# Attention and expert block: one transfer each for sums and reciprocals, modulation read in place, other order tables

## The chip, the cores and the metric

The kernel runs on one core of a Trainium2 chip. The metric is the device time of one execution in microseconds (us), lower is better. Five engines work in parallel and meet at semaphores: TensorE (PE) multiplies matrices, VectorE (DVE), ScalarE (ACT) and GpSimd (POOL) do elementwise work, and SyncE (SP) issues all DMA transfers, one after the other. An instruction that waits holds up everything behind it on its own engine.

## The reference

The input is `x`, 32 batches of 512 tokens by 256 features, and one condition row `c` per batch. Six rows per batch come from `mod = silu(c) @ wmod`: shifts, scales and gates.

```python
h = layernorm(x) * (1 + ca) + sa
q, k, v = split(h @ w_qkv.T + b_qkv)              # 16 heads of 16
scores = q @ k.T / 4 + (-(i - j) for j <= i, else -1e30)
x = x + ga * ((softmax(scores) @ v) @ w_out.T + b_out)
h = layernorm(x) * (1 + cb) + sb
p = softmax(h @ gate_W.T)                         # 8 experts
cnt[e] = (number of p > 0.3 if e == 1, the rest of the 8 if e == 0, else 0)
x = x + gb * ((sum over e of cnt[e] * p[e] * (h @ expert_W[e].T)) @ out_W.T)
```

`ga` and `gb` are first moved away from zero (at least 0.25 in size). Only experts 0 and 1 ever get a weight, so the kernel multiplies their matrices with `out_W` once at the start.

## The kernel before

The work of one batch spans about four rounds, and one round (`i` in the code) works on several batches at once: while the scores of batch `i` are taken, batch `i+1` gets its projections and row maxima, batch `i+2` its first statistics, and batches `i-1` and `i-2` go through the output projection, the second normalisation, the gate and the experts. There are 36 rounds, -2 to 33; in the middle ones all of this goes on.

A round has 16 slots, one for each head. In slot `t` the PE takes the scores of head `t` of batch `i` in three groups (`score`, lines L628 and L633) and beside them, in the other half of its rows, a head of the row maxima eight slots away (`row_score`, L644 and L648). ACT takes the exponential of each score group (`exp`, L714), DVE reduces each group of the other kind to maxima (`maxima`, L906). The PE may not overwrite a bank before ACT or DVE has read it. This repeating part is the same in every slot. All else is side work, and five tables, one per engine, say in which slot and at which of four places in it each piece stands, and for which batch (`PE_AT`, `ACT_AT`, `DVE_AT`, `POOL_AT`, `SP_AT`; `play` reads them). An engine works through its own list strictly in order and waits wherever a semaphore is not there yet. For POOL and SP, which have no repeating part, the tables set an order and nothing else.

The side work that the change and the prediction touch:

- Maxima to scores. Heads go in four groups of four (group 0 to 3). When the maxima of a group are reduced, `rmax` (DVE) folds them, `mt` (PE, L586) turns them, `negm` (ACT, L754) negates them, and `load_aug` (SP, L411, two DMAs) puts them into a row of the query tile `qs`. The PE may not begin the scores of the group, in slot 0, 4, 8 or 12, until both have landed. For group 2 the last maxima fall into slot 3, and the scores begin in slot 8.
- Projections. `qk` (PE) makes queries and keys, `qk_hi` and `qk_lo` (ACT, DVE) split them into two halves of 16 bits, `store_qk` (SP, L387 and L389) writes them to memory, `load_stack` (SP, L403 and L404, four DMAs for a group) reads them back in the layout of the scores.
- Sums. `pv` (PE, L679 and L685) weighs the values, `ou` (ACT, L768) evicts the result of a group, which holds 16 rows of sums and one row of denominators per head; `store_ou` (SP, L419) writes it to `ou_d` in memory. When all four groups are there, `load_z` (SP, L424) reads the denominators into `zc`, `invert` (DVE, L918) takes their reciprocals `zr`, `store_rz` (SP, L437) writes them to `rz_d`, `load_o` (SP, L431) reads the sums into `oc`, and `load_rz` (SP, L443) reads the reciprocals, each repeated over the 16 rows of its head, into `rz`. `om` (POOL, L1041) multiplies the two, one half of the channels at a time; `oh` and `ol` (ACT, DVE) split the product, and `out` (PE) projects it.
- Modulation. At the start `modT` gets the four modulation columns of all batches in SBUF. For each batch SP copies four numbers per partition from `modT` to `mod_a` (L379) and four to `mod_c` (L461); `hf_a`, `hh_a`, `hf_c`, `hh_c` (ACT, L723 and L730) take scale and bias from these copies. `load_a` (L375) waits for the `hh_a` of the batch before it may overwrite `mod_a`, and SP stands still until then.

SP's list runs almost a round ahead in its numbers: what its table calls the end of round `i` happens beside the first half of the PE's round `i+1`. In the order of time, the stretch that matters runs: `load_a` with `mod_a`, `store_res`, `load_stack` 3, `load_aug` 1, `store_ou` 2 and 3, `store_qk` 0, `load_c`, `load_z`, `store_qk` 1, `load_ga`, `load_o` twice, `store_rz`, `load_gb`, `load_stack` 0, `load_aug` 2, `load_rz` with `mod_c` between its two halves.

Of the kernel before, what the change touches and what calls it, by code (L numbers as in the profile page):

```python
# [63 lines left out]
DVE_AT = {
    0: [(0, "ot", 1, -2), (3, "bn_c", 0, -2)],
    1: [(0, "bn_c", 1, -2), (3, "bn_c", 2, -2)],
    2: [(0, "bn_c", 3, -2), (2, "ag_c", 0, -2)],
    3: [(2, "qk_lo", 0, 1)],
    4: [(0, "qk_lo", 1, 1), (3, "bn_a", 0, 2)],
    5: [(0, "rmax", 2, 0), (1, "invert", 0, -1)],  # L70
    6: [(2, "gate_max", 0, -2)],
    7: [(0, "gate_rest", 0, -2), (2, "zs", 0, -2), (3, "qk_lo", 2, 1), (3, "rmax", 3, 0)],
    8: [(2, "bn_a", 1, 2), (3, "bn_a", 2, 2)],
    9: [(1, "bn_a", 3, 2), (3, "qk_lo", 3, 1)],
# [5 lines left out]
}  # L80
POOL_AT = {
    0: [(0, "x1", 1, -1)],
    1: [(0, "spread", 2, 1), (0, "hl_a", 0, 2)],
    2: [(0, "hl_a", 1, 2), (0, "norm_c", 0, -1)],
    3: [(0, "hl_c", 0, -1)],
    5: [(0, "spread", 3, 1), (0, "hl_c", 1, -1)],
    9: [(0, "xg", 0, 0)],
    10: [(0, "om", 0, 0)],
    11: [(0, "om", 1, 0), (0, "finish", 0, -1)],
    13: [(0, "finish", 1, -1), (0, "spread", 0, 2), (0, "norm_a", 0, 3)],  # L90
    14: [(0, "x1", 0, 0)],
    15: [(0, "spread", 1, 2)],
}
SP_AT = {
    0: [(0, "load_aug", 2, 0), (0, "load_rz", 0, -1), (0, "load_modc", 0, -1), (0, "load_rz", 1, -1)],
    1: [(0, "store_qk", 2, 1), (0, "load_stack", 1, 1), (0, "load_aug", 3, 0), (0, "store_ou", 0, 0)],
    2: [(0, "store_qk", 3, 1), (0, "load_stack", 2, 1), (0, "store_ou", 1, 0)],
    3: [(0, "load_aug", 0, 1), (0, "load_a", 0, 3), (0, "store_res", 0, -2)],
    4: [(0, "load_stack", 3, 1)],
    5: [(0, "load_aug", 1, 1)],  # L100
    6: [(0, "store_ou", 2, 0)],
    7: [(0, "store_ou", 3, 0)],
    9: [(0, "store_qk", 0, 2), (0, "load_c", 0, 0)],
    10: [(0, "load_z", 0, 0), (0, "store_qk", 1, 2)],
    12: [(0, "load_ga", 0, 0), (0, "load_o", 0, 0), (0, "load_o", 1, 0), (0, "store_rz", 0, 0)],
    13: [(0, "load_gb", 0, -1)],
    15: [(0, "load_stack", 0, 2)],
# [1012 lines left out]
```

## Time and profile before

| what | us |
|---|---|
| three runs, median (lowest to highest) | 1740.07 (1736.43 to 1743.45) |
| the profiled execution | 1738.57 |
| its span, first to last instruction | 1736.6 |
| PE busy in the span | 1574.8 (91%) |
| DVE, ACT, POOL busy | 1335.8, 1180.5, 805.3 |
| granted PE clock, mean | 0.965 |

Shares are means over a start, 29 like rounds and an end. In a round a busy PE is one whose matmuls overlap in the pipeline, and their ends are modelled, so the waits of the PE say more than its busy share. SP's issues are not counted as busy at all; they have their own rows.

### The profile page before, as it was taken

To read this page: it belongs to the slowest core of one execution; us is meant where nothing else is said; L and a number is where in the kernel's file an instruction comes from. 1 tells how busy PE (TensorE), PEld (TensorE's weight loads), DVE (VectorE), ACT (ScalarE), POOL (GpSimd) and SP (SyncE) were. 2 spreads that over 40 slices of the span, in tenths; PEclk is the share of its full clock that TensorE was granted. 3 is DMA by queue.
4 is the path that set the end of the run, shared out by engine and by line. 5 is a ranking of instruction groups with operands and counts; after the bars stand their busy time and mean duration, and the time that the engine had idled before them with its cause. 6 is when DMAs were issued, how large, how long until landed. Compare 5 with 4: busy or idle time off the path is not lost.

```text
span 1736.6 us, 56545 instructions
## 1 busy us (share of the span) xinstructions
PE 1574.8 (91%) x21456; PEld 908.1 (52%) x21456; DVE 1335.8 (77%) x3072; ACT 1180.5 (68%) x2466; POOL 805.3 (46%) x871
## 2 busy tenths in 40 slices
PE   5788999999999999999999999999999999999875
PEld 4355555555555555555555555555555555555542
DVE  4677887887878787887888887787888878888732
ACT  1276777777767677777777776776777767777661
POOL 1113544455534455544455554444555445455345
PEclk8699999999999999999999999999999999999996
DMA  3234455444445444345544434454444554444431
GB/s 124 80 110 139 155 158 156 152 140 137 132 141 167 152 133 147 116 149 158 164 157 133 144 122 146 158 162 143 144 141 122 154 158 155 148 142 135 134 105 45
DMA packets 212052, 241.23 MB, mean 139 GB/s; under 512 B 33246, under 2 KB 158118, under 8 KB 211782
## 3 DMA queue, kind: packets, MB, share of 16 engines
q1 hardware_dynamic: 211788, 237.62, 43.6%
q8 instruction: 177, 2.90, 0.7%
q14 instruction: 87, 0.71, 0.1%
HBM read 135.06 MB, written 101.81 MB: 136 GB/s over the span
## 4 chain that ended last, share of the span: by engine, by line
PE 52%; DMA 15%; SPq 12%; ACT 8%; issue 6%; DVE 6%; POOL 2%; POOLq 0%; ACTq 0%; DVEq 0%
PE ps L534 21%; PE ps L633 10%; DMA zc<-ou_d 6%; ACT prob L714 6%; PE ps L628 5%; PE ps L679 5%; PE ps L685 5%; DMA ou_d<-ou 3%; DMA qs<-negm 3%; SPq L404 3%; SPq L411 3%; PE ps L648 2%; DVE mxp L906 2%; SPq L403 2%; ACT hh_a L730 2%
## 5 line engine op out<-in xcount | busy, mean ns | idle before, releaser
L906 DVE TENSOR_REDUCE mxp<-ps 128x4 f32<-128x512 f32 (+1 forms) x1536 | 870.3, 597 | 270.5 <-PE ps L648 261.2
L714 ACT ACTIVATE prob<-ps 128x512 f32<-128x512 f32 (+1 forms) x1536 | 760.4, 528 | 267.2 <-PE ps L633 260.2
L633 PE MATMUL ps<-qs,kz 50*128 50x128 f16 (+2 forms) x3584 | 470.0, 242 | 25.2 <-DVE mxp L906 21.1
L648 PE MATMUL ps<-kz,qs 49*128 49x128 f16 (+1 forms) x4096 | 477.0, 234 | 2.9 <-DVE mxp L906 2.9
L633 PEld LDWEIGHTS ps<-qs,kz 50*128 50x128 f16 x3584 | 263.1, 95 | 241.5 <-ACT prob L714 143.5
L648 PEld LDWEIGHTS ps<-kz,qs 49*128 49x128 f16 x4096 | 276.8, 95 | 9.5 <-DVE mxp L906 5.1
L628 PE MATMUL ps<-mk 64*128 64x256 bf16 x1024 | 199.9, 275 | 76.9 <-DMA qs<-negm 38.9
L685 PE MATMUL ps<-prob,va 128*32 128x384 f32 (+2 forms) x3072 | 237.8, 381 | 0.0
L644 PE MATMUL ps<-mk 64*128 64x256 bf16 x1024 | 202.7, 279 | 6.2 <-DMA kz<-qk_d 4.5
L679 PE MATMUL ps<-prob,va 128*32 128x128 f32 x4096 | 204.6, 283 | 0.0
L1041 POOL TENSOR_TENSOR om<-oc,rz 128x512 f32<-128x512 f32 x64 | 81.4, 1272 | 208.4 <-DMA rz<-rz_d 200.4
L1063 POOL TENSOR_TENSOR zg<-zs,gb_bc 128x512 f32<-128x512 f32 x64 | 82.2, 1284 | 204.7 <-DVE zs L852 204.7
L628 PEld LDWEIGHTS ps<-mk 64*128 64x128 bf16 x1024 | 62.4, 94 | 201.3 <-issue 79.5
L1047 POOL TENSOR_TENSOR xg<-xc,ga_bc 128x1024 f32<-128x1024 f32 x32 | 75.2, 2350 | 137.7 <-issue 126.0
L1024 POOL TENSOR_TENSOR hl_c<-hf_c,hh_c 128x512 f16<-128x512 f32 x64 | 74.2, 1159 | 109.5 <-ACT hh_c L730 109.5
L741 ACT ACTIVATE qk_st<-ps,bqk 128x512 f16<-128x512 f32 x128 | 87.3, 682 | 55.2 <-PE ps L534 54.5
L679 PEld LDWEIGHTS ps<-prob,va 128*32 128x32 f32 x4096 | 88.1, 108 | 61.9 <-issue 21.3
L1024 POOL TENSOR_TENSOR hl_a<-hf_a,hh_a 128x512 f16<-128x512 f32 x64 | 74.3, 1161 | 74.5 <-ACT hh_a L730 71.6
L1055 POOL TENSOR_TENSOR x<-ot,xg 128x512 f32<-128x512 f32 x64 | 81.4, 1273 | 54.9 <-DVE ot L846 54.7
L534 PE MATMUL ps<-moe_hi,hh_c 128*128 128x512 f16 x256 | 103.8, 405 | 0.0
L838 DVE SCALAR_TENSOR_TENSOR qk_st<-ps,bqk,qk_st 128x512 f16<-128x512 f32 x128 | 95.4, 746 | 10.1 <-ACT qk_st L741 8.4
L534 PE MATMUL ps<-moe_hi,hl_c 128*128 128x512 f16 x256 | 102.9, 402 | 0.0
(116 smaller groups left out, 2911.5 us busy)
## 6 DMA issues: line engine op xcount, KB each, us to landing
qk_d<-qk_st SPq DMA_DIRECT2D x128, 256.0 KB, 2.4
ou_d<-ou SPq DMA_DIRECT2D x128, 256.0 KB, 2.2
qs<-qk_d SPq DMA_DIRECT2D x256, 96.0 KB, 2.8
kz<-qk_d SPq DMA_DIRECT2D x256, 96.0 KB, 3.0
xa<-in_L_attn_x SPq DMA_DIRECT2D x32, 512.0 KB, 3.8
qk_d<-qk_st SPq DMA_DIRECT2D x128, 128.0 KB, 3.1
xc<-in_L_attn_x SPq DMA_DIRECT2D x32, 512.0 KB, 4.0
oc<-ou_d SPq DMA_DIRECT2D x64, 256.0 KB
```

The source lines that it names most:

```text
L534: x_ = mm(dst, a, b, start=(n == 0), stop=(n == len(pairs) - 1))
L628: x_ = mm(bank.rearrange("p (t k) -> p t k", t=QT)[:, :, HALF * m:HALF * m + HALF], mask_key(2 + m)[half], EYE[half].rearrange("p (t k) -> ...
L633: x_ = mm(bank[:, col:col + w * P], kz[rows, h // 2, kt * P:(kt + 1) * P], qs[rows, h // 2, qt * P:(qt + w) * P], start=(n > 0), stop=(n > ...
L644: x_ = mm(bank.rearrange("p (t k) -> p t k", t=QT)[:, :, HALF * m:HALF * m + HALF], mask_key(m)[half], EYE[half].rearrange("p (t k) -> p t ...
L648: x_ = mm(bank[:, col * P:(col + w) * P], qs[rows, h // 2, qt * P:(qt + 1) * P], kz[rows, h // 2, kt * P:(kt + w) * P], start=(n > 0), sto ...
L679: x_ = mm(ps[32 * j:32 * j + 32, PVB, kt * P:(kt + 1) * P], va[:, kt, h, :], prob[:, h % 8, kt * P:(kt + 1) * P], start=(kt == 0), stop=(k ...
L685: x_ = mm(ps[32 * j:32 * j + 32, PVB, (kt + 1) * P:S], va[:, kt, h, :], prob[:, h % 8, PCOL[kt]:PCOL[kt] + w], start=False, stop=(kt == LA ...
L714: nc.scalar.activation(prob[:, h % 8, at:at + w], ps[:, ST + n, 0:w], ACT.Exp, scale=1.0 / FS).then_inc(s["exp_done"], 1)
L741: nc.scalar.activation(qk_st[:, k, 0, :], ps[:, MISC + BANK["qk", n], :], ACT.Identity, bias=bqk[:, 2 * k + n // 2:2 * k + n // 2 + 1]).th ...
L838: v.scalar_tensor_tensor(qk_st[:, kk, 1, :], ps[:, MISC + BANK["qk", n], :], bqk[:, 2 * kk + n // 2:2 * kk + n // 2 + 1], qk_st[:, kk, 0, ...
L906: v.tensor_reduce(mxp[:, g % 2, at, first:first + apart * (BLOCKS[n] - 1) + 1:apart], bank.rearrange("p (m k) -> p m k", k=P), AX.X, ALU.m ...
L1024: q.tensor_tensor(hl[:, n, :], hf[:, n, :], hh[:, n, :], ALU.subtract).then_inc(s[hl_sem], 1)
```

## The change

`load_o` becomes one DMA for all 16 heads. Its source is ordered by row within the head first and head second, so that partition `p` of `oc` holds row `p // 8` of heads `2 * (p % 8)` and `2 * (p % 8) + 1`: an even head in the first half of the free dimension and the odd one in the second. `load_rz` becomes one DMA in the same order. Each had been two DMAs of 8 heads. The two semaphores of each become one, so `om` of either half now waits for the whole of both. The output weights and the value bias are permuted to fit: at the start DVE writes a permuted copy `wo_p` of `w_out`, in two instructions, and the PE turns that copy, behind a new semaphore wait. `mod_a`, `mod_c` and their loads are gone: ACT's four steps take scale and bias from columns of `modT`, and `load_a` no longer waits for `hh_a`. All five tables and the choice of the PE's two side banks (`BANK`) are new numbers. The repeating part of the slots is untouched, and so is the amount of work on every engine but SP.

```diff
     5: [(1, "v", 0, 1), (1, "mt", 2, 0), (3, "pv", 3, 0), (3, "pv", 1, 0)],     # PE_AT, before
     6: [(1, "pv", 2, 0), (2, "mt", 2, 0), (2, "gate", 0, -2)],                  # PE_AT, after
...
             def load_a(b, _):
                 wait(sp, "xna_ready", b * QT)
                 sp.dma_start(xa[:], x[b].rearrange("(t p) d -> p t d", p=P)).then_inc(s["xa_loaded"], 16)
-                wait(sp, "hha_ready", b * 2)
-                sp.dma_start(mod_a[:], modT[:, b, 0:4]).then_inc(s["moda_loaded"], 16)
...
-            def load_o(b, c):
+            def load_o(b, _):
                 wait(sp, "ou_stored", (b + 1) * 64)
                 wait(sp, "om_ready", b * 2)
-                src = ou_d.rearrange("(c h r) t -> c h r t", c=DC, r=32)[c, :, 0:HD, :]
-                sp.dma_start(oc[:, c, :], src).then_inc(s[f"oc_loaded{c}"], 16)
+                src = ou_d.rearrange("(h r) t -> r h t", r=32)[0:HD]
+                sp.dma_start(oc[:].rearrange("p c t -> p (c t)"), src).then_inc(s["oc_loaded"], 16)
...
-            def load_rz(b, c):
+            def load_rz(b, _):
                 wait(sp, "rz_stored", (b + 1) * 16)
                 wait(sp, "om_ready", b * 2)
-                src = rz_d[8 * c:8 * c + 8, :].rearrange("h (o t) -> h o t", o=1).broadcast_to([8, HD, S])
-                sp.dma_start(rz[:, c, :], src).then_inc(s[f"rz_loaded{c}"], 16)
+                src = rz_d.rearrange("(o h) t -> o h t", o=1).broadcast_to([HD, H, S])
+                sp.dma_start(rz[:].rearrange("p c t -> p (c t)"), src).then_inc(s["rz_loaded"], 16)
...
-            def load_modc(b, _):
-                wait(sp, "hhc_ready", b * 2)
-                sp.dma_start(mod_c[:], modT[:, b, 4:8]).then_inc(s["modc_loaded"], 16)
...
+            pe.wait_ge(s["set_dve"], WO_P)
+            for c in range(DC):
+                for k in range(DC):
+                    x_ = turn(12 + c * 2 + k, wo_p[:, k, c * P:(c + 1) * P])
...
+            dve.wait_ge(s["ld_w"], W_LOADS * 16)
+            for u in range(DC):
+                step(v.tensor_copy(wo_p[:, u, :].rearrange("p (c r a) -> p c r a", c=DC, r=HD),
+                                   wo_nat[:, u, :].rearrange("p (a c r) -> p c r a", c=DC, r=HD)))
```

SP, the stretch around the reciprocals, before. `oc` are the sums, `rz_d<-zr` the reciprocals on their way out, `qs` and `kz` from `qk_d` the four DMAs of `load_stack` 0, `qs<-negm` the two of `load_aug` 2:

```order
L452 DMA ga_bc<-rows_d 128x512
L431 DMA oc<-ou_d 128x1x512 x2
L437 DMA rz_d<-zr 64x128
L456 DMA gb_bc<-rows_d 128x256
L403 DMA qs<-qk_d 48x2x512
L404 DMA kz<-qk_d 48x2x512
L403 DMA qs<-qk_d 48x2x512
L404 DMA kz<-qk_d 48x2x512
L411 DMA qs<-negm 1x8x128 x2
L443 DMA rz<-rz_d 128x1x512
L461 DMA mod_c<-modT 128x4
L443 DMA rz<-rz_d 128x1x512
```

The same stretch of SP in the changed kernel, with the stores of `qk` 0 ahead of it:

```order
L370 DMA qk_d<-qk_st 128x1024
L372 DMA qk_d<-qk_st 128x512
L433 DMA ga_bc<-rows_d 128x512
L418 DMA rz_d<-zr 64x128
L386 DMA qs<-qk_d 48x2x512
L387 DMA kz<-qk_d 48x2x512
L386 DMA qs<-qk_d 48x2x512
L387 DMA kz<-qk_d 48x2x512
L394 DMA qs<-negm 1x8x128 x2
L413 DMA oc<-ou_d 128x2x512
L424 DMA rz<-rz_d 128x1x1024
```

The sums are now loaded behind `load_aug` 2 instead of ahead of the reciprocals, `load_gb` has left the stretch, and both stores of the first queries and keys stand behind `load_z`.

ACT in slots 4 to 6, before. `negm` is that of group 2, `vst` an eviction of values, `prob` the exponentials (512, 512 and 256 wide in each slot):

```order
L714 ACTIVATE prob<-ps 128x256
L714 ACTIVATE prob<-ps 128x512 x2
L747 ACTIVATE vst<-ps 128x512
L754 ACTIVATE negm<-ps 16x128
L714 ACTIVATE prob<-ps 128x256
L714 ACTIVATE prob<-ps 128x512 x2
L773 ACTIVATE gexp<-gsub 128x32
```

The same stretch of ACT in the changed kernel:

```order
L695 ACTIVATE prob<-ps 128x512 x2
L695 ACTIVATE prob<-ps 128x256
L729 ACTIVATE vst<-ps 128x512
L695 ACTIVATE prob<-ps 128x512
L736 ACTIVATE negm<-ps 16x128
L750 ACTIVATE ou<-ps 128x512
L695 ACTIVATE prob<-ps 128x512
```

`negm` of group 2 has moved from slot 5, ahead of the last exponential there, to slot 6, behind the first one.

DVE around the reciprocal, before, in slot 5 (`st_a` are statistics, `mxt` is `rmax` 2, `mxp` the maxima):

```order
L906 TENSOR_REDUCE mxp<-ps 128x4 x2
L906 TENSOR_REDUCE mxp<-ps 128x2
L817 BN_STATS st_a<-xa 128x6
L912 TENSOR_REDUCE mxt<-mxp 128x16
L906 TENSOR_REDUCE mxp<-ps 128x4
L918 RECIPROCAL zr<-zc 64x128
```

The same in the changed kernel, in slot 4:

```order
L888 TENSOR_REDUCE mxp<-ps 128x4 x2
L799 BN_STATS st_a<-xa 128x6
L900 RECIPROCAL zr<-zc 64x128
L888 TENSOR_REDUCE mxp<-ps 128x2
L799 BN_STATS st_a<-xa 128x6
```

The reciprocal stands two reductions of maxima earlier, and `rmax` 2 now behind it.

## Rows read from the trace of the kernel before

**Rows 1.** DVE's reciprocals at the two ends of the like rounds; start, length, idle before.

```profile
135.67 0.94 DVE L918 RECIPROCAL zr<-zc 64x128 f32<-64x128 f32 x1 [2.58 <-DMA zc<-ou_d]
...
1605.47 0.94 DVE L918 RECIPROCAL zr<-zc 64x128 f32<-64x128 f32 x1 [1.22 <-DMA zc<-ou_d]
```

**Rows 2.** Busy time of each engine between the two, and PE's granted clock.

```profile
135.67:1605.47 1469.80, 1378.98 (x19304) 793.93 (x19308) 1190.21 (x2740) 1062.70 (x2226) 721.95 (x779) 0.98 0.47 145
```

**Rows 3.** Waits in the same stretch: us in total, times, longest.

```profile
PE ps L628 <- DMA qs<-negm: 38.9, 37, 1.8
DVE zr L918 <- DMA zc<-ou_d: 35.7, 25, 3.1
PE ps L628 <- DVE mxp L906: 28.3, 22, 2.8
```

**Rows 4.** SP's own waits in the same stretch.

```profile
SPq L379 <- ACT hh_a L730: 197.8, 28, 7.3
```

**Rows 5.** SP in one round, in order of time: start, length.

```profile
883.93 0.54 SPq L379 DMA_DIRECT2D mod_a<-modT  x1
...
889.12 0.86 SPq L419 DMA_DIRECT2D ou_d<-ou  x2
...
897.12 0.52 SPq L437 DMA_DIRECT2D rz_d<-zr  x1
...
900.21 1.37 SPq L411 DMA_DIRECT2D qs<-negm  x2
902.57 0.61 SPq L443 DMA_DIRECT2D rz<-rz_d  x1
...
903.86 0.61 SPq L443 DMA_DIRECT2D rz<-rz_d  x1
```

**Rows 6.** ACT in that round: `ou` 3, `negm` 2, `negm` 3, `oh` 0.

```profile
885.40 0.59 ACT L768 ACTIVATE ou<-ps 128x512 f32<-128x512 f32 x1
...
896.42 0.25 ACT L754 ACTIVATE negm<-ps 16x128 f16<-16x128 f32 x1
...
906.61 0.27 ACT L754 ACTIVATE negm<-ps 16x128 f16<-16x128 f32 x1 [1.07 <-PE ps L586]
...
913.20 0.71 ACT L779 ACTIVATE oh<-om,bv 128x512 f16<-128x512 f32 x1
```

**Rows 7.** PE in that round: start of slot 8, its `qk` 3, `mt` 3, slot 9.

```profile
904.23 0.28 PE L628 MATMUL ps<-mk 64*128 64x256 bf16 x1 [0.28 <-DMA qs<-negm]
...
905.00 0.39 PE L534 MATMUL ps<-hh_a,wqkv_hi 128*128 128x512 f16 x1
...
906.30 0.27 PE L586 MATMUL ps<-ident,mxt 128*16 128x128 f32 x1
...
906.63 0.27 PE L628 MATMUL ps<-mk 64*128 64x256 bf16 x1
```

**Rows 8.** The chain that ended last: two `load_aug` 2 landings, a gate.

```profile
849.64 4.85 DMA qs<-negm
...
900.93 3.25 DMA qs<-negm
...
1050.91 0.71 PE ps L534 x24
```

**Rows 9.** Two neighbouring stretches of another round; columns as in rows 2.

```profile
1411.00:1413.00 2.00, 0.86 (x19) 0.52 (x19) 2.00 (x5) 1.97 (x5) 0.00 (x0) 1.00 0.28 68
1413.00:1415.00 2.00, 1.95 (x18) 1.15 (x19) 1.51 (x4) 0.94 (x2) 0.10 (x1) 0.50 0.65 197
```

**Rows 10.** POOL in that round: the two halves of `om`.

```profile
906.37 1.27 POOL L1041 TENSOR_TENSOR om<-oc,rz 128x512 f32<-128x512 f32 x1 [5.58 <-DMA rz<-rz_d]
...
909.46 1.27 POOL L1041 TENSOR_TENSOR om<-oc,rz 128x512 f32<-128x512 f32 x1 [1.81 <-DMA rz<-rz_d]
```

**Rows 11.** A load of 512 KB: KB each, median us to landing.

```profile
xa<-in_L_attn_x SPq DMA_DIRECT2D x32, 512.0 KB, 3.8
```

**Rows 12.** The start: a DVE copy of 128 by 512.

```profile
25.90 0.69 DVE L976 COPY vst<-ps 128x512 f32<-128x512 f32 x1
```

More of the change, by code:

```diff
@@ L27 @@
 PE_AT = {
[6 rows of a table removed]
-    6: [(2, "gate", 0, -2), (3, "moe", 0, -2)],
[4 rows of a table removed]
-    11: [(2, "moe", 2, -2), (3, "moe", 3, -2)],
-    12: [(2, "pv", 0, 0), (3, "pv", 3, 0)],
-    13: [(2, "mt", 0, 1), (2, "v", 1, 1), (3, "pv", 1, 0)],
[7 rows of a table added]
+    7: [(1, "moe", 0, -2)],
[6 rows of a table added]
     14: [(2, "out", 0, -1)],
-    15: [(1, "pv", 2, 0)],
+    15: [(1, "pv", 1, 0), (1, "pv", 3, 0)],
 }
 BANK = {("ta", 0): 1, ("ta", 1): 0, ("mt", 1): 1, ("qk", 0): 1, ("qk", 1): 0, ("t2", 0): 1, ("t2", 1): 0,
-        ("mt", 2): 0, ("v", 0): 1, ("gate", 0): 0, ("qk", 2): 0, ("moe", 0): 1, ("mt", 3): 0, ("qk", 3): 1,
-        ("moe", 1): 0, ("moe", 2): 1, ("moe", 3): 0, ("mt", 0): 1, ("v", 1): 0, ("out", 0): 1, ("out", 1): 0}
+        ("mt", 2): 1, ("v", 0): 1, ("gate", 0): 0, ("qk", 2): 0, ("moe", 0): 1, ("mt", 3): 1, ("qk", 3): 1,
+        ("moe", 1): 0, ("moe", 2): 1, ("moe", 3): 0, ("mt", 0): 1, ("v", 1): 1, ("out", 0): 1, ("out", 1): 0}
@@ L62 @@
-    15: [(2, "ou", 2, 0)],
+    0: [(1, "hf_a", 1, 1), (2, "hh_a", 0, 1), (3, "hh_a", 1, 1)],
+    1: [(1, "negm", 1, 0)],
+    2: [(0, "ou", 3, -1)],
+    3: [(0, "qk_hi", 0, 1), (2, "qk_hi", 1, 1)],
+    4: [(0, "hf_c", 0, -2), (1, "hh_c", 0, -2), (3, "hf_c", 1, -2)],
+    5: [(0, "hh_c", 1, -2)],
+    6: [(0, "vst", 0, 1), (1, "negm", 2, 0), (1, "ou", 0, 0), (3, "gate_exp", 0, -2)],
+    7: [(3, "z0", 0, -2)],
+    8: [(1, "qk_hi", 2, 1), (1, "negm", 3, 0), (3, "qk_hi", 3, 1)],
+    10: [(1, "z0", 1, -2), (2, "oh", 0, -1)],
@@ L63 @@
+    11: [(2, "z0", 2, -2)],
+    12: [(0, "ou", 1, 0), (2, "oh", 1, -1), (3, "z0", 3, -2)],
+    13: [(0, "vst", 1, 1), (2, "negm", 0, 1)],
+    15: [(1, "ou", 2, 0), (3, "hf_a", 0, 2)],
 }
 DVE_AT = {
[L65 to L71, printed above, removed]
@@ L80 @@
+    6: [(3, "gate_max", 0, -2)],
+    7: [(1, "gate_rest", 0, -2)],
+    8: [(0, "zs", 0, -2), (0, "rmax", 3, 0), (2, "qk_lo", 2, 1), (3, "bn_a", 3, 2)],
+    10: [(0, "qk_lo", 3, 1), (2, "zs", 1, -2)],
+    11: [(3, "ag_a", 0, 2)],
+    12: [(1, "zs", 2, -2), (1, "ol", 0, -1), (2, "rmax", 0, 1)],
+    13: [(0, "ol", 1, -1), (3, "zs", 3, -2)],
+    14: [(2, "ot", 0, -1)],
 }
 POOL_AT = {
-    0: [(0, "x1", 1, -1)],
-    1: [(0, "spread", 2, 1), (0, "hl_a", 0, 2)],
-    2: [(0, "hl_a", 1, 2), (0, "norm_c", 0, -1)],
@@ L85 @@
[L85 to L92, printed above, removed]
+    0: [(0, "hl_a", 0, 2), (0, "hl_a", 1, 2), (0, "norm_c", 0, -1), (0, "hl_c", 0, -1), (0, "spread", 3, 1),
+        (0, "hl_c", 1, -1), (0, "xg", 0, 0), (0, "om", 0, 0), (0, "om", 1, 0), (0, "norm_a", 0, 3),
+        (0, "finish", 0, -1), (0, "finish", 1, -1)],
@@ L93 @@
+    1: [(0, "spread", 0, 2), (0, "x1", 0, 0)],
+    2: [(0, "spread", 1, 2)],
+    3: [(0, "spread", 2, 2), (0, "x1", 1, 0)],
 }
 SP_AT = {
[L95 to L107, printed above, removed]
+    0: [(0, "load_a", 0, 3), (0, "load_z", 0, 0), (0, "store_qk", 1, 2), (0, "store_qk", 0, 2), (0, "load_ga", 0, 0),
+        (0, "store_rz", 0, 0), (0, "load_stack", 0, 2), (0, "load_aug", 2, 1), (0, "load_o", 0, 0),
+        (0, "load_rz", 0, 0), (0, "load_stack", 1, 2), (0, "store_qk", 2, 2), (0, "store_ou", 0, 1),
+        (0, "load_aug", 3, 1), (0, "load_c", 0, 1), (0, "store_qk", 3, 2)],
@@ L108 @@
+    1: [(0, "store_ou", 1, 1), (0, "load_stack", 2, 2), (0, "load_aug", 0, 2), (0, "store_res", 0, -1),
+        (0, "load_gb", 0, 0), (0, "store_ou", 2, 1)],
+    2: [(0, "load_stack", 3, 2), (0, "load_aug", 1, 2), (0, "store_ou", 3, 1)],
 }
 C_LOADS, M_LOADS, W_LOADS = 2, 2, 9
-SILU, SILU_T, MOD, ROWS, OW_T, WEIGHTS, MOE = 3, 5, 9, 17, 18, 28, 32
+SILU, SILU_T, MOD, ROWS, WO_P, OW_T, WEIGHTS, MOE = 3, 5, 9, 17, 19, 20, 30, 34
 PE_SILU_T, PE_MOD, PE_TURNED, PE_MOE = 1, 2, 3, 4
@@ L366, in _ @@
                 sp.dma_start(qs[at:at + 1, :, :], qaug_d).then_inc(s["kaug_loaded"], 16)
-            wait(sp, "set_dve", MOD)
-            sp.dma_start(mod_a[:], modT[:, 0, 0:4]).then_inc(s["moda_loaded"], 16)
             wait(sp, "set_dve", ROWS)
@@ L415, in store_ou @@
                 wait(sp, "ou_ready", b * 4 + g + 1)
-                for c in range(DC):
-                    wait(sp, f"oc_loaded{c}", b * 16)
+                wait(sp, "oc_loaded", b * 16)
                 wait(sp, "zc_loaded", b * 16)
@@ L1035, in normalise @@
             def normalise(b, c):
-                wait(pool, f"oc_loaded{c}", (b + 1) * 16)
-                wait(pool, f"rz_loaded{c}", (b + 1) * 16)
+                wait(pool, "oc_loaded", (b + 1) * 16)
+                wait(pool, "rz_loaded", (b + 1) * 16)
                 wait(pool, "oh_ready", b * 2)
```

53 lines of the change are left out of this document (23 added, 30 removed), and 31 rows, old and new, of tables (ACT_AT, DVE_AT, PE_AT).

## The prediction

> **What bounds the kernel now.** I read the busy table of the like rounds first, then the waits of the PE in them, then one round in order of time on SP, ACT and PE. The 32 reciprocals mark the rounds: from the one at 135.67 to the one at 1605.47 there are 29 periods, so a round takes 1469.80 / 29 = 50.68 us [rows 1]. In that stretch the PE is busy 1378.98 us, far more than DVE (1190.21) and ACT (1062.70), so the PE's own list is what a round is made of, and what can still go is the 1469.80 - 1378.98 = 90.8 us, 3.1 a round, in which it stands [rows 2]. The waits say for what: 38.9 us for the transfer of the negated maxima (`qs<-negm`, `load_aug`), 28.3 at the first matmul of a slot for DVE's maxima [rows 3], and 23.6 for all else.
>
> Both named waits begin at SP. `negm` 2 is done at 896.42 + 0.25 = 896.67, but SP issues its transfer only at 900.21, 3.5 us later, because it first sends off the sums, the reciprocals, `load_gb` and `load_stack` 0; the second of the two lands 3.25 us after 900.93, and slot 8 of the PE begins at 904.23 behind it [rows 5 to 8]. The other one: `ou` 3 is evicted at 885.40 + 0.59 = 885.99, but SP's stores of the sums begin at 889.12, 3.1 us later, since SP stood at `mod_a` until 883.93 and then had seven issues to make first [rows 5, 6]. So the denominators come late to DVE, which waits 35.7 us for them in all, and the maxima behind the reciprocal are late for the PE [rows 3]. The 197.8 us for which SP stands at `mod_a` [rows 4] are the root of it: nothing needs those four numbers then, but all of SP's list hangs behind them.
>
> A wait costs more than its length. In the round of 1403 the PE is busy 0.86 of 2 us, and in the next 2 us its granted clock is 0.50, the lower of the two levels [rows 9]. Over the 29 rounds the mean is 0.98 [rows 2]; time at the lower level does half the work, so 0.02 x 1469.80 = 29 us are lost there (22 to 37, as 0.98 is rounded).
>
> **The change part by part.** Modulation in place. SP loses two issues a round and the stand at `mod_a`; ACT reads the same four columns, a partition's scalar each, from another tile. I take no cost for it on ACT: it is idle for a quarter of the stretch [rows 2]. A gain there has no ground, since it ran when its turn came.
>
> The wait for the negated maxima, 38.9 us. SP's new list has neither the sums nor `load_gb` ahead of `load_aug` 2, only the reciprocals and `load_stack` 0. So SP is likely to stand there when `negm` 2 ends. But `mt` and `negm` of group 2 have moved about a slot later, to slot 6. From the start of `mt` to that of `negm` it is 906.61 - 906.30 = 0.31, `negm` takes 0.27, and from the first issue to the landing it is 0.72 + 3.25 = 3.97: 4.55 us in all [rows 5 to 8]. What the PE has left to do ahead of slot 8 from there: `mt` with the third group of slot 6, 906.63 - 906.30 = 0.33; the gate, 0.71; slot 7 with 905.00 - 904.23 = 0.77 for its first two groups and 0.22 for the third; `moe` 0 and `qk` 2, six full matmuls each, 906.30 - 905.00 = 1.30: 4.63 us [rows 7, 8]. The two are equal. With the longer landing, 4.85 [rows 8], the PE waits 4.55 + 1.60 - 4.63 = 1.5 us; with a shorter one, not at all. I take 0.2 us a round, nearest to the shorter row, since less now goes off just ahead of it: 6 us of the 38.9 stay (0 to 45).
>
> The wait for maxima, 28.3 us. `ou` 3 stands a little earlier in ACT's list, and SP, which no longer stands at `mod_a`, is free when it ends: up to 3.1 us sooner. DVE takes the reciprocal two reductions earlier, which gives back about 1. DVE's wait was 35.7 / 29 = 1.2 us a round, so 2 us of gain clear it on the mean. I leave 6 of the 28.3 (0 to 28).
>
> The other 23.6 us, in slots where DVE or ACT is briefly the later one: the new lists spread this otherwise (slot 0 of DVE now holds four statistics, slot 7 fewer steps). I take it as unchanged; bounds are 0 and twice that.
>
> One transfer each. Two issues fewer on SP (0.61 each [rows 5]). `om` now waits for the whole of sums and reciprocals, where before its first half began at 906.37 and the second at 909.46 [rows 10]. The halves of 256 KB took 3.2 us (902.57 + 0.61 to 906.37) and 5.0 (903.86 + 0.61 to 909.46) from issue to use [rows 5, 10]. A row of 512 KB in another place has 3.8 [rows 11]. I take 5 for the pair of loads: they are issued until about 1.4 us ahead of slot 8, so `om` begins 3.6 after it, against 906.37 - 904.23 = 2.1 before. `oh` begins at 913.20, 5.6 us after the end of the first `om` [rows 6, 10], so 1.5 later is covered: nothing. At 10 us, twice the slower half, it would be 0.9 late (26 us over 29 rounds).
>
> The Trainium skill says in "Perfetto Trace Analysis", DMA Optimizations, that splitting transfers lets some start sooner, which speaks against the merge; the 3.1 us between the two halves of `om` are such a start. By that rule alone the merge costs 3.1 us once, at the end of the kernel where nothing covers it, and the time would be 3 us above mine.
>
> The start. DVE copies 128 by 256 twice more, on its chain, and the PE turns four blocks behind that. A copy of 128 by 512 took 0.69 [rows 12], so two of half the size take 0.35 to 0.69 each, and the PE and two semaphores come to about as much: 2 us (0 to 3).
>
> The sum. The profiled execution took 1738.57 us. Off: 38.9 - 6 = 32.9 and 28.3 - 6 = 22.3, together 55.2 us, 61% of the PE's standing time. Of the 29 us of lower clock half come back: 15 (0 to 29). On: 2 at the start. 1738.57 - 55.2 - 15 + 2 = 1670.4. The median of the runs shown, 1740.07, is 1.5 above that execution, so I predict 1672; a round would take about 48.3 us.
>
> **The rivals.**
>
> Slower: the wait at slot 8 grows. `mt` 2 has been put where path and cover are equal, and `load_stack` 0 stands right ahead. If every landing is like the longer row, the wait is 1.5 a round instead of 0.2: +38 us. A wait of that size is what drops the clock: then the 15 us don't come back, and 2 us at half the clock cost 1.0 more in each round: +29. 1672 + 38 + 15 + 29 = 1754. It decides from about 1.1 us of wait with the drop of clock. For it: the landing of 4.85 is in this trace. Against it: that was behind the halves of the sums.
>
> Half of it: the merged loads or the denominators are late. At 10 us for the pair `om` is 0.9 late in each round, ACT stands at `oh`, and the exponentials behind it: 1672 + 26 = 1698. For it: 1 MB goes off at once. Against it: 512 KB in 3.8 us.
>
> No change: the loads are no faster, and the waits only move to other slots, where DVE has little to spare (1190.21 / 29 = 41 of 50.7 us a round are work [rows 2]). Then 1740. Against it: SP's stand at `mod_a` has really no successor in the list.
>
> More: all named waits go, and the clock stays up: 1672 - 12 - 14 = 1646. The Trainium skill gives a ground for it in "DMA: Bandwidth & Descriptors", Why a DMA increments its semaphore by 16 and not by 1: a transfer is spread over as many engines, up to 16, as divide the outermost dimension of both sides. By that rule the old halves, eight heads outermost, ran on 8 engines, ahead of `load_aug`, whose eight rows use the same ones, and the new loads, 16 rows outermost, use 16. That 256 KB took 5.0 us where 512 KB have 3.8 agrees with it.
>
> **How the numbers follow.** Forecast 1672, 0.48, for itself from 1655 to 1688; half of it 1698, 0.18; more 1646, 0.12; no change 1740, 0.08; slower 1754, 0.14. About 0.5% (9 us) is what a measurement of this kernel tells from no change. Faster holds the forecast, the half and the more: 0.78; same 0.08; slower 0.14. A range from 1630 to 1742 leaves out the slower case and the tails of the more.
>
> **What would show it.** Right: a round of about 48.3 us; the PE's wait for `qs<-negm` in the like rounds below 15 us; SP's issue of `load_aug` 2 within 0.3 us of the end of `negm` 2; stores of `ou` 3 within 0.5 of its eviction; a mean clock of 0.99. Wrong: a PE that stands as long as before at slot 8, at `rz<-rz_d` behind `oh`, or for maxima in slots 0, 7 or 11. The forecast fails as a whole if PE's standing time in 29 rounds is still above 80 us.

## The result, and the profile after it

The changed kernel takes 1655.82 us (median of 8 runs, 1653.63 to 1658.09), the kernel before, on the same chip, 1738.57 (8 runs, 1733.56 to 1743.45). The ratio is 0.9525, 95% interval 0.9509 to 0.9541: 83 us off, where 66 to 68 were forecast.

The busy table of the 29 like rounds, from reciprocal to reciprocal as in [rows 1], changed kernel (stretch; its length; busy us of PE, weight loads, DVE, ACT, POOL; granted clock; DMA share; GB/s):

```profile
135.73:1522.92 1387.19, 1345.18 (x19316) 800.43 (x19312) 1188.77 (x2742) 1055.82 (x2225) 735.48 (x776) 1.00 0.53 154
```

Against [rows 2] the 29 rounds are 82.6 us shorter, 47.83 us each instead of 50.68; what lies around them is the same (1653.9 - 1387.19 = 266.7 us, 266.8 before). PE stands for 1387.19 - 1345.18 = 42.0 us instead of 90.8, 48.8 less, and is busy for 33.8 us less with the same matmuls. So there are two gains.

The waits of PE, then of SP, in that stretch (us in total, times, longest):

```profile
PE ps L608 <- DVE mxp L888: 24.4, 33, 0.8
PE ps L613 <- DVE mxp L888: 8.2, 33, 0.7
PE ps L613 <- ACT prob L695: 5.6, 28, 0.2
PE ps L608 <- DMA qs<-negm: 0.2, 1, 0.2
...
SPq L394 <- ACT negm L736: 192.1, 80, 4.2
```

The 38.9 us for `qs<-negm` of [rows 3] are gone (0.2), and so is DVE's wait for the denominators. SP's stand for `hh_a` [rows 4] is gone too; SP now stands 192.1 us for `negm` itself, which means that it is there when `negm` ends. But 24.4 us of waits for maxima are left of 28.3.

One round of the changed kernel in order of time (start, length, idle before), in pieces from SP, ACT, PE and POOL:

```profile
891.21 0.60 ACT L750 ACTIVATE ou<-ps 128x512 f32<-128x512 f32 x1 [0.19 <-PE ps L665]
892.24 0.37 SPq L401 DMA_DIRECT2D ou_d<-ou  x1
...
904.78 0.28 PE L566 MATMUL ps<-ident,mxt 128*16 128x128 f32 x1
905.09 0.27 ACT L736 ACTIVATE negm<-ps 16x128 f16<-16x128 f32 x1 [0.19 <-PE ps L566]
905.38 1.38 SPq L394 DMA_DIRECT2D qs<-negm  x2
906.86 0.60 SPq L413 DMA_DIRECT2D oc<-ou_d  x1
907.55 0.57 SPq L424 DMA_DIRECT2D rz<-rz_d  x1
909.57 0.27 PE L608 MATMUL ps<-mk 64*128 64x256 bf16 x1
...
914.52 2.50 POOL L1028 TENSOR_TENSOR om<-oc,rz 128x512 f32<-128x512 f32 x2 [8.00 <-DMA rz<-rz_d]
...
918.35 0.73 ACT L761 ACTIVATE oh<-om,bv 128x512 f16<-128x512 f32 x1
```

`negm` 2 ends at 905.36 and SP issues at 905.38; before, 3.5 us lay between them [rows 5, 6]. Slot 8 begins at 909.57 without a wait, 4.79 us after `mt` 2. `ou` 3 ends at 891.81 and its store begins 0.43 us later, not 3.1. Of the chain that ended last PE now makes up 74%; before, it was 52%, with 15% for DMA and 12% for SP's issues. Before, then in the changed kernel:

```profile
PE 52%; DMA 15%; SPq 12%; ACT 8%; issue 6%; DVE 6%; POOL 2%; POOLq 0%; ACTq 0%; DVEq 0%
```

```profile
PE 74%; DVE 12%; issue 7%; ACT 4%; DMA 2%; POOL 1%; SPq 0%; POOLq 0%; DVEq 0%; ACTq 0%
```

### The profile page after: what moved, and what is told of

Same layout as the page of the kernel before. It is cut to its first block, busy times and chain, and to the rows that moved or that the text cites. A ratio compares the mean times of both kernels' runs of the same rounds, so it can differ in the third digit from the quotient of the medians.

```text
span 1653.9 us, 56230 instructions
## 1 busy us (share of the span) xinstructions
PE 1542.5 (93%) x21456; PEld 917.8 (55%) x21456; DVE 1334.4 (81%) x3074; ACT 1173.4 (71%) x2466; POOL 820.5 (50%) x871
## 4 chain that ended last, share of the span: by engine, by line
PE 74%; DVE 12%; issue 7%; ACT 4%; DMA 2%; POOL 1%; SPq 0%; POOLq 0%; DVEq 0%; ACTq 0%
PE ps L514 29%; PE ps L613 13%; PE ps L665 8%; PE ps L659 7%; PE ps L608 6%; DVE mxp L888 5%; PE ps L628 4%; DVE st_c L799 2%; PE ps L537 2%; DVE ve_c L813 2%; ACT prob L695 2%; PE ps L624 1%; PE ps L566 1%; ACT oh L761 1%; ACT z L743 1%
## 5 line engine op out<-in xcount | busy, mean ns | idle before, releaser
L888 DVE TENSOR_REDUCE mxp<-ps 128x4 f32<-128x512 f32 (+1 forms) x1536 | 879.7, 596 | 203.6 <-PE ps L628 195.1
L608 PE MATMUL ps<-mk 64*128 64x256 bf16 x1024 | 196.8, 272 | 31.3 <-DVE mxp L888 26.3
L659 PE MATMUL ps<-prob,va 128*32 128x128 f32 x4096 | 208.5, 281 | 0.0
L624 PE MATMUL ps<-mk 64*128 64x256 bf16 x1024 | 200.4, 276 | 7.5 <-DMA kz<-qk_d 5.6
L659 PEld LDWEIGHTS ps<-prob,va 128*32 128x32 f32 x4096 | 95.8, 108 | 80.2 <-issue 39.7
L998 POOL TENSOR_TENSOR rs_a<-ve_a,neg_half 128x4 f32<-128x4 f32 x32 | 32.7, 1020 | 196.7 <-DVE nm_a L814 196.7
L514 PE MATMUL ps<-hh_a,wqkv_hi 128*128 128x512 f16 x256 | 99.3, 388 | 0.0
L514 PE MATMUL ps<-moe_lo,hh_c 128*128 128x512 f16 x256 | 99.2, 388 | 0.0
```

The lines of the kernel that those rows point to most:

```text
L514: x_ = mm(dst, a, b, start=(n == 0), stop=(n == len(pairs) - 1))
L608: x_ = mm(bank.rearrange("p (t k) -> p t k", t=QT)[:, :, HALF * m:HALF * m + HALF], mask_key(2 + m)[half], EYE[half].rearrange("p (t k) -> ...
L624: x_ = mm(bank.rearrange("p (t k) -> p t k", t=QT)[:, :, HALF * m:HALF * m + HALF], mask_key(m)[half], EYE[half].rearrange("p (t k) -> p t ...
L659: x_ = mm(ps[32 * j:32 * j + 32, PVB, kt * P:(kt + 1) * P], va[:, kt, h, :], prob[:, h % 8, kt * P:(kt + 1) * P], start=(kt == 0), stop=(k ...
L888: v.tensor_reduce(mxp[:, g % 2, at, first:first + apart * (BLOCKS[n] - 1) + 1:apart], bank.rearrange("p (m k) -> p m k", k=P), AX.X, ALU.m ...
```

## The experiments

The change has three parts: modulation in place, merged loads, new tables. The first question is which of them pays. Each run is given against the kernel before on its own chip.

### Modulation in place alone (mod_only)

```
-    0: [..., (0, "load_rz", 0, -1), (0, "load_modc", 0, -1), (0, "load_rz", 1, -1)],
+    0: [..., (0, "load_rz", 0, -1), (0, "load_rz", 1, -1)],
-                wait(sp, "hha_ready", b * 2)
-                sp.dma_start(mod_a[:], modT[:, b, 0:4]).then_inc(s["moda_loaded"], 16)
```

ACT reads `modT` as in the changed kernel; all else is as before.

> The kernel before with one part of the change: ACT reads the modulation in modT, the 64 small loads and SP's stand at mod_a are gone; tables and transfers as before. Theory A (the stand of SP at mod_a is the root of both named waits): the stores of the sums of group 3 go off 3.1 us sooner, the 28.3 us of waits for maxima fall to about 6 and a part of the 38.9 us for the negated maxima goes, about 1700 us. Theory B (the place of the steps in the lists is what counts): SP still has sums, reciprocals and load_gb ahead of load_aug 2, and the reciprocal stands where it stood, so at most 10 us go: 1730 us. Theory C (the halves of sums and reciprocals are slow transfers ahead of load_aug 2): no gain, 1738 us.

Measured: 1684.8 us, ratio 0.9718 (0.9678 to 0.9758). More than half of the gain, about 47 us, comes with this part alone, more than any theory gave it. The waits behind it fell less than theory A had it: PE still stands 17.7 us for maxima, where 6 were expected, and DVE 23.7 us for the denominators, of 35.7. Waits of PE and DVE in its 29 rounds:

```profile
PE ps L618 <- DVE mxp L898: 17.7, 18, 2.1
PE ps L618 <- DMA qs<-negm: 11.4, 15, 1.6
...
DVE zr L910 <- DMA zc<-ou_d: 23.7, 21, 2.3
```

### Merged loads alone (merge_only)

```
-            def load_o(b, c):   # and load_rz, for c in 0, 1
+            def load_o(b, _):   # sums and reciprocals in one transfer each
```

> The kernel before with one part of the change: sums and reciprocals in one transfer each, weights permuted to fit; modulation copies and tables as before (the second entries of the two loads are dropped). Theory C: load_aug 2 lands sooner, the 38.9 us of the PE's wait for it fall to about half, 1715 us, and the wait of om shrinks. Theories A and B: SP is two issues shorter, the stand stays; 1730 to 1738 us, and om's first half begins later than before.

Measured: 1731.49 us, ratio 1.0003 (0.9977 to 1.0028): nothing. SP still stands for `hh_a`, and the wait for `negm` falls from 38.9 us to 31.9 only, not to half. The rows are SP's and PE's waits in its 29 rounds:

```profile
SPq L381 <- ACT hh_a L733: 197.6, 28, 7.3
...
PE ps L631 <- DMA qs<-negm: 31.9, 27, 1.9
PE ps L631 <- DVE mxp L909: 27.6, 25, 2.1
```

### Both parts, under the tables of before (old_tables)

```
 PE_AT, ACT_AT, DVE_AT, POOL_AT, SP_AT: as before, without load_modc and the second load_o and load_rz
```

> Both structural parts of the change, with the tables of the kernel before. Theory A: 1690 us, as the stand is gone and SP has four issues fewer. Theory C: 1700 us. Theory B: 1725 us or more, since the order is the old one; most of the gain of 83 us is then that of the tables.

Measured: 1681.37 us, ratio 0.9682 (0.9634 to 0.973). That is 3 us below `mod_only`, less than the runs of either kernel differ among themselves, so the merge shows no gain here either. Its rounds, and three neighbouring stretches of one of them (columns as above):

```profile
136.10:1545.93 1409.83, 1367.58 (x19347) 792.33 (x19349) 1190.62 (x2741) 1056.52 (x2229) 720.74 (x779) 0.99 0.51 152
...
478.10:480.10 2.00, 0.02 (x4) 0.00 (x0) 1.26 (x2) 0.42 (x3) 0.00 (x0) 0.96 0.90 219
480.10:482.10 2.00, 1.62 (x24) 1.17 (x25) 1.10 (x3) 0.58 (x2) 1.18 (x1) 0.50 0.36 92
482.10:484.10 2.00, 2.00 (x28) 1.05 (x26) 1.89 (x8) 1.01 (x4) 1.17 (x1) 0.50 0.79 207
```

PE stands here for 1409.83 - 1367.58 = 42.3 us, as long as in the changed kernel, but its rounds together take 22.6 us more, and nearly all of that is busy time. Its longest wait is 2.4 us, that of the changed kernel 0.8: after the one at 478 the granted clock is at its lower level for some 6 us.

### New tables alone (tables_only)

```
-PE_AT ... SP_AT of before
+PE_AT ... SP_AT of the changed kernel, with load_modc and the second load_o and load_rz put in
```

> The new tables alone: SP copies the modulation again (load_a with its wait and mod_a, mod_c between the halves of the reciprocals) and loads sums and reciprocals in two halves each, behind load_aug 2 as the new order has it. Theory B: 1665 us or less, nearly the whole gain. Theory A: in the new order load_a stands where hh_a has long been done, so the stand is gone here too; also about 1665 us, and the waits of SP at mod_a fall from 197.8 us to under 20. Theory C: 1700 us, with om late for oh, since the halves are slow.

Measured: 1655.16 us, ratio 0.9547 (0.9518 to 0.9577): the whole gain, with the copies and the halves kept. PE waits in its rounds:

```profile
PE ps L616 <- DVE mxp L894: 23.4, 31, 0.8
...
PE ps L616 <- DMA qs<-negm: 0.9, 2, 0.7
```

So there are two ways to be rid of SP's stand, and what they gain doesn't add up: in the new order SP comes to the copy when `hh_a` is done, and the wait never arises. Under the new tables the two parts of structure are worth nothing that can be measured.

### Is it the stand? (mod_stand, old_late_a, old_later_a, stand_new)

`mod_stand` puts only the wait back into `mod_only`, without the copy:

```
                 sp.dma_start(xa[:], ...).then_inc(s["xa_loaded"], 16)
+                wait(sp, "hha_ready", b * 2)
```

> The kernel with the modulation read in place under the old tables (1684.8 us), and in load_a, behind x's transfer, SyncE again waits for hh_a as it did ahead of the copy; no copy is issued. Theory A (the stand with the queue behind it is what costs): SyncE shows about 200 us at that wait, PE's wait for qs<-negm rises from 11 to 30 us or more, and the time goes back to 1720 to 1735 us. Rival C (the copies' own issues and transfers, 0.5 us twice a round, are what cost): the time stays at 1685 within 8 us.

Measured: 1729.11 us, ratio 0.9974 (0.9953 to 0.9994). The wait alone costs 44 us, nearly the whole gain of `mod_only`; for the copies' own issues and transfers some 4.5 us are left (1 to 8 by the interval). The forecast of 30 us or more for `negm` was too high, though: it is 16.2, and the maxima take the larger part. Waits of SP, PE and DVE in the rounds:

```profile
SPq L456 <- ACT hh_a L722: 188.9, 27, 7.0
...
PE ps L619 <- DVE mxp L899: 34.7, 27, 2.4
PE ps L624 <- DVE mxp L899: 18.0, 17, 1.8
PE ps L619 <- DMA qs<-negm: 16.2, 29, 1.7
...
DVE zr L911 <- DMA zc<-ou_d: 41.2, 27, 2.6
```

The opposite try, moving `load_a` out of the way in the kernel before, failed twice. First behind `store_ou` 3:

```
-    3: [(0, "load_aug", 0, 1), (0, "load_a", 0, 3), (0, "store_res", 0, -2)],
+    3: [(0, "load_aug", 0, 1), (0, "store_res", 0, -2)],
-    7: [(0, "store_ou", 3, 0)],
+    7: [(0, "store_ou", 3, 0), (0, "load_a", 0, 3)],
```

> The kernel before, its modulation copies, split loads and all other tables kept; only load_a (the next x and its modulation copy) stands later in SyncE's table, behind store_ou 3 of slot 7 in place of slot 3, when hh_a has long been computed. Theory A (what costs in the old order is that SyncE stands for hh_a with the whole queue behind it): the stand of 6.8 us a round goes and the time falls as with the modulation read in place, to 1680 to 1695 us. Rival C (the gain of reading the modulation in place came from the two transfers and their waits that went, not from the stand): about 1733 us, no change.

Measured: 1724.83 us, ratio 0.9967 (0.9941 to 0.9993). Neither theory had this. The stand is gone and the wait for `negm` with it, but `zc` is now queued behind `load_a`, and PE's wait moves to the maxima behind DVE's reciprocal:

```profile
PE ps L628 <- DVE mxp L906: 59.1, 31, 3.9
PE ps L628 <- DMA qs<-negm: 3.0, 3, 1.5
...
DVE zr L918 <- DMA zc<-ou_d: 64.8, 30, 4.1
```

Then behind `load_z`, in slot 10:

```
-    10: [(0, "load_z", 0, 0), (0, "store_qk", 1, 2)],
+    10: [(0, "load_z", 0, 0), (0, "store_qk", 1, 2), (0, "load_a", 0, 3)],
```

> The kernel before with load_a moved further back, behind load_z and store_qk 1 of slot 10, so that neither the stand for hh_a nor load_a's own two issues stand ahead of the load of the sums' row (zc). Behind slot 7 the stand and PE's wait for qs<-negm went (38.9 to 3.0 us in 29 rounds), but VectorE stood 64.8 us for zc and PE 59.1 us for the maxima. If zc behind load_a's issues and its 512 KB was what took the gain: VectorE's stand for zc falls to 20 to 36 us, PE's for the maxima to 30 or less, and the time to 1680 to 1700 us. If the stand never was what costs in the old order (rival C): 1720 us or more again, with the wait somewhere else.

Measured: 1849.89 us, ratio 1.0657 (1.0602 to 1.0711). I had not looked at when `x` itself is needed. In the rounds DVE's wait for `zc` is gone, but it stands for `xa`:

```profile
DVE st_a L817 <- DMA xa<-in_L_attn_x: 129.4, 28, 5.7
...
PE ps L586 <- DVE mxt L912: 110.7, 28, 5.1
```

Neither place is good in the old order; these two runs tell nothing against the stand, and nothing for it.

`stand_new` makes SP stand in the new order: `tables_only`, with `load_a` five steps earlier, ahead of `load_gb`, `store_ou` 2, `load_stack` 3, `load_aug` 1 and `store_ou` 3. So that the first batches are loaded, SP's list also begins one round earlier.

```
-    0: [(0, "load_a", 0, 3), (0, "load_z", 0, 0), ...
-        (0, "load_gb", 0, 0), (0, "store_ou", 2, 1)],
+    0: [(0, "load_z", 0, 0), ...
+        (0, "load_a", 0, 4), (0, "load_gb", 0, 0), (0, "store_ou", 2, 1)],
```

> The new tables with the old structure (modulation copied by transfers, two transfers each for sums and reciprocals; 1655.2 us), and in SyncE's table load_a moved three entries earlier, ahead of load_gb, store_ou 2 and load_stack 3, so that SyncE stands again for hh_a, about 6 us in each round. Theory A (the stand as such is what costs, wherever it is): some 1.6 us a round as in the old order, about 1700 us. Theory B (a stand costs only by the transfer queued behind it that has the least time to spare; behind this one stand loads that are needed 8 us later): the stand shows in SyncE's waits with 150 to 200 us, and the time stays within 5 us of 1655.

Measured: 1663.05 us, ratio 0.96 (0.9567 to 0.9632), 7.9 us above `tables_only`. SP's stand there:

```profile
SPq L367 <- ACT hh_a L718: 159.7, 28, 8.9
```

Some 160 us of stand cost 8 us here, a little more than theory B allowed, where 189 cost 44 in `mod_stand`. So the length of a stand doesn't give its price. In `mod_stand` the load of the denominators and `negm` wait behind it, and DVE stands 41.2 us for the first; in `stand_new` DVE stands 5.9.

### The place of the large load (o_first)

```
-        (0, "store_rz", 0, 0), (0, "load_stack", 0, 2), (0, "load_aug", 2, 1), (0, "load_o", 0, 0),
+        (0, "store_rz", 0, 0), (0, "load_o", 0, 0), (0, "load_stack", 0, 2), (0, "load_aug", 2, 1),
```

> The changed kernel with the load of the sums (load_o) ahead of load_stack 0 and load_aug 2 in SyncE's queue, where SyncE otherwise stands for negm 2: the sums' transfer starts some 4 us sooner, as the split would also have let it. If the start of the sums' transfer bounds anything: om starts sooner and the time falls by 5 us or more. If the reciprocals' transfer comes last anyway, or om has slack: om does not move or moves for nothing, and the time stays at 1655 within 4 us. If the large transfer holds up aug 2 behind it: PE waits for qs<-negm again, over 10 us in all, and the time rises.

Measured: 1681.13 us, ratio 0.971 (0.967 to 0.9751), 25 us worse than the changed kernel. PE waits in its rounds:

```profile
PE ps L608 <- DVE mxp L888: 23.9, 32, 0.8
PE ps L608 <- DMA qs<-negm: 12.0, 12, 2.1
PE ps L608 <- DMA kz<-qk_d: 9.0, 6, 1.9
```

The third expectation holds: 512 KB sent off ahead of `load_stack` 0 and `load_aug` 2 make both of them late. For `load_aug` 2 it is the landing that comes late and not the issue, as SP still stands 192.6 us for `negm`. The 21.0 us of DMA waits are nearly the whole of the loss. So the margin at slot 8 is real and small, and having the large load behind it is part of what the new order does well.

### The 0.8 us that are left (agc_1_2, agc_1_3, agc_split)

In each round of the changed kernel PE waits 0.81 us at slot 2. DVE, POOL and PE there, in order of time:

```profile
888.84 2.29 POOL L1011 TENSOR_TENSOR hl_a<-hf_a,hh_a 128x512 f16<-128x512 f32 x2 [1.57 <-ACT hh_a L711]
889.60 0.37 DVE L810 BATCH_NORM_AGGREGATE mv_c<-st_c 128x2 f32<-128x6 f32 x4
890.00 1.15 DVE L813 TENSOR_SCALAR ve_c<-mv_c 128x4 f32<-128x4 f32 x1
891.06 0.16 DVE L814 TENSOR_SCALAR nm_c<-mv_c 128x4 f32<-128x4 f32 x1
891.13 1.01 DVE L888 TENSOR_REDUCE mxp<-ps 128x4 f32<-128x512 f32 x2
891.96 0.27 PE L608 MATMUL ps<-mk 64*128 64x256 bf16 x1 [0.81 <-DVE mxp L888]
```

`ve_c` is four numbers per partition and takes 1.15 us; `nm_c`, of the same shape behind it, 0.16. It begins as the second `hl_a` has begun and ends with it, 0.01 to 0.03 us behind it in 28 of the 29 rounds. In the kernel before, nearly every `ve_c` began 0.03 us ahead of the end of an `hl_a`, and took 0.17:

```profile
L831 DVE TENSOR_SCALAR ve_c<-mv_c x32: 170/171/333, 172.3 to 1711.7; 128x4 f32<-128x4 f32 x32
```
To test what that costs, `ag_c`, which issues `mv_c`, `ve_c` and `nm_c`, is moved by one place, and by two:

```
-    1: [(1, "ag_c", 0, -2)],
+    1: [(2, "ag_c", 0, -2)],     # agc_1_2; agc_1_3: (3, "ag_c", 0, -2)
```

> The changed kernel with one number altered: VectorE's aggregation step ag_c stands one place later in slot 1, so that the small ve_c operation no longer falls under GpSimd's hl_a subtraction. Theory P (VectorE's small operation is held up while GpSimd's runs): ve_c falls from 1.14 us back to about 0.17 us, the tensor engine's wait of 0.81 us at slot 2 goes, 29 rounds give 20 to 24 us, so about 1632 to 1636 us. Rival Q (VectorE is simply late there, whatever stands in front of the maximum): ve_c may shorten but the wait only moves to the next slot, and the time stays at 1655 within 4 us.

> The changed kernel with ag_c moved two places later in slot 1, to the end of the slot. Theory P: ve_c is as clear of hl_a as one place later, so the gain is the same, about 1632 to 1636 us, unless xn_c comes too late for the transposes at slot 4 (then some of it is lost there). Rival Q: the wait moves with ag_c to the maximum of slot 3, the time stays at 1655 within 4 us.

Measured: 1635.59 us (ratio 0.9442, 0.9416 to 0.9469) and 1630.07 us (0.941, 0.9384 to 0.9436). `ve_c` in the changed kernel, and then in the two (shortest, median and longest of 32, in ns):

```profile
L813 DVE TENSOR_SCALAR ve_c<-mv_c x32: 170/1143/1149, 170.7 to 1628.9; 128x4 f32<-128x4 f32 x32
```

```profile
L813 DVE TENSOR_SCALAR ve_c<-mv_c x32: 170/545/751, 172.4 to 1609.8; 128x4 f32<-128x4 f32 x32
```

```profile
L813 DVE TENSOR_SCALAR ve_c<-mv_c x32: 170/180/397, 171.5 to 1601.5; 128x4 f32<-128x4 f32 x32
```

The less of it lies under `hl_a`, the shorter it is, and PE's wait goes rather than moves; waits and rounds in the last one:

```profile
PE ps L613 <- DVE mxp L888: 8.2, 33, 0.7
PE ps L613 <- ACT prob L695: 5.6, 28, 0.2
PE ps L608 <- DVE mxp L888: 1.3, 4, 0.5
```

```profile
135.49:1497.30 1361.81, 1343.21 (x19316) 799.21 (x19312) 1162.39 (x2742) 1052.78 (x2225) 735.39 (x776) 1.00 0.54 157
```

Theory P has the mechanism right, with one miss: it held one place to be enough, and there `ve_c` still takes 0.55 us, a part of it under `hl_a`. `agc_1_3` beats both kernels: 26 us below the changed one, PE standing 18.6 us in 29 rounds.

`agc_split` is the same edit on `tables_only`, to see whether the structure's worth had been hidden under that wait:

```
-    1: [(1, "ag_c", 0, -2)],
+    1: [(3, "ag_c", 0, -2)],
```

> New tables with the old structure (modulation copied, sums and reciprocals in two transfers each), with ag_c two places later in slot 1. If the structure is worth nothing once the tables are new: 1630 us, within 4 us of the changed kernel with the same edit (1630.07). If the structure's worth was hidden under the wait at slot 2: PE waits for negm or prob take its place, 1636 us or more.

Measured: 1630.4 us, ratio 0.9411 (0.9381 to 0.9442). It had not.

## Why the prediction was right, and where not

The direction, the bound and the order of the size were right: 1672 against 1655.82, with a round of 47.83 us where 48.3 were forecast. The sum is 14 us high, and its terms came out unlike: 18 us too much was taken off for the maxima, and 33 us too little for all the rest (5.8 for `negm`, 6.2 for the other waits, 8.8 for the clock, 10.0 for busy time that no term had, 2.1 for the start). That the time fell into the forecast's own range of 1655 to 1688, by 0.8 us, is therefore in part luck; it lies nearer to the 1646 of the case of more.

**The wait for `negm`.** Forecast to fall from 38.9 to 6, it fell to 0.2. The path from `mt` 2 was put at 4.55 us and the cover at 4.63; the cover is 4.79 and was enough in all rounds but one. SP issues within 0.02 us of the end of `negm` 2 in the round shown, as forecast.

**The wait for maxima: the step that failed.** Forecast to fall from 28.3 to 6, it fell to 24.4. Its cause as given, late denominators, holds for the old order: DVE's wait for `zc` and PE's for maxima go together there, 23.2 and 16.4 us in `old_tables`, 35.7 and 28.3 before, 64.8 and 59.1 in `old_late_a`, none and 0.5 in `old_later_a`. It did go: the store of `ou` 3 comes after 0.43 us, and DVE no longer waits for `zc`. But the new order of DVE and POOL put `ve_c` under `hl_a`, and that wait has the same name in the table. `agc_1_3` shows it: with `ve_c` elsewhere 1.3 us are left. The term was 18 us too large for the kernel that was to be forecast. A total by name of wait doesn't say that it is the same wait.

**The other waits.** Left at 23.6; they are 42.0 - 24.4 - 0.2 = 17.4. The three make up the 48.8 that PE stands less, where 55.2 were forecast.

**The clock: the term that was mis-sized.** 29 us were read from the rounded mean and half of it, 15, was to come back. Cut into stretches of 2 us and summed as (1 - granted clock) x 2 us, the rounds before lose 23.8 us in 734 stretches, those of the changed kernel 0.0 in 693, and those of `old_tables` 8.6. So all of it came back. The choice of a half took the clock to follow the standing time; `old_tables` and the changed kernel stand equally long (42.3 and 42.0), and only the one with single waits of up to 2.4 us loses clock. The length of one wait is not all, though: `tables_only`, whose longest is 0.8 us, loses 1.7 us at one place, where after six waits of 0.3 to 0.7 us between 139 and 154 the granted clock is at its lower level for some 3 us. What decides stays open.

PE's busy time fell by 33.8, so 10 us are not the clock's, and no term of the sum had them. `old_tables` has such a rest too, 22.4 - 8.6 = 13.8 more than the changed kernel for the same matmuls. With the busy time of each stretch multiplied by its granted clock, six kernels with the old tables have 1351 to 1359 us, six with the new ones 1343 to 1348; only `old_later_a`, whose PE stands far longer, falls out of this with 1339. So the rest goes with the tables, all five of which are new; what in them costs it was not tried and stays open.

**The root.** The prediction took SP's stand at `mod_a` to be the root of the waits. `mod_stand` shows it for the old order: the wait alone costs 44 us. It is not the whole root there, as `mod_only`, without it, keeps 17.7 us of waits for maxima and 11.4 for `negm`. What the prediction did not see is that the new tables remove the stand by themselves (`tables_only`), so that the modulation in place, which it gave the credit, adds nothing to them.

**One transfer each.** The loads take 908.12 to 914.52, 6.4 us, not 5, and `om` begins 4.95 us after slot 8, not 3.6. It is covered all the same: `oh` 0 has no idle before it. The Trainium skill's remark in "Perfetto Trace Analysis", DMA Optimizations, that split transfers let some start sooner, was to be worth 3.1 us at the end; around the rounds `tables_only`, with the halves, has 1653.0 - 1387.69 = 265.3 us against 266.7. The 1.4 us are less than the 4.5 by which executions of the changed kernel differ, so no run here shows it. The Trainium skill's rule in "DMA: Bandwidth & Descriptors", Why a DMA increments its semaphore by 16 and not by 1, stood for the case of more; `merge_only` at 1.0003 shows no gain from it here. That case's other half, the clock fully back, is what came true.

**The start.** Forecast +2 us; around the rounds there is -0.1.

**The rivals.** Slower hung on the margin at slot 8. `o_first` shows its mechanism with its price, 25 us, so it was a real danger, with less clock lost than was feared (the mean stays at 1.00). Half of it fell with the covered `om`. No change was right in that a wait moved to another slot where DVE is late, the 24.4 us at slot 2; but it is shorter than what went, and SP's stand has no successor in front of an urgent load.

## What to carry to other kernels

Price a stand in an in-order queue by the most urgent transfer behind it and not by its length, and before a large load is moved, look up which small one it will stand ahead of. Before adding the gains of two edits, ask whether both remove the same wait. When an engine is nearly always busy, many short waits can cost less than a few long ones with the same sum (`old_tables` against the changed kernel; one such pair is no rule), and a tiny operation that suddenly takes 1 us is a hint to look at what runs beside it.

## What the hardware showed that I had not expected

A DVE operation of 128 by 4 takes 0.17 us alone and 1.14 in the median when it begins just behind an `hl_a` of POOL. Not all of DVE's work is held so: `mv_c` runs 0.37 us beside the first `hl_a`. The kernel before had this elsewhere: its gate step `gp`, 128 by 32 with both inputs from SBUF, took 191 ns at best and 2362 at worst. Of its 32 the 20 that begin under an `xg` of POOL (2.35 us) all end 0.03 to 0.06 us behind it, whenever they began, and the 12 that meet none take 0.19 us. In the changed kernel, where only 4 meet an `xg`, the median is 193:

```profile
L876 DVE TENSOR_TENSOR gp<-gexp,grec x32: 191/440/2362, 186.8 to 1722.8; 128x32 f32<-128x32 f32 x32
```

```profile
L858 DVE TENSOR_TENSOR gp<-gexp,grec x32: 191/193/603, 187.5 to 1639.9; 128x32 f32<-128x32 f32 x32
```

The Trainium skill says in "SBUF — State Buffer", SBUF: two separate sides, that DVE and GpSimd share a pair of ports as an exclusive lock, which a DVE operation needs if it has two inputs from SBUF or runs in a mode that uses two ports: whichever begins first keeps it for its whole instruction, and the other is blocked. `gp` has two such inputs, and that it ends with its `xg` agrees with this. `ve_c` has one; that it ends with `hl_a` agrees if it runs in a mode of two ports, which no run here shows. That the ports are the reason, rather than something else the two engines share, no run here shows by itself.
